# Loading the last expert's gate and up weights in one run ahead of the third gather, in an adaLN transformer layer with eight experts

## The chip, the cores and the metric

The kernel runs on the eight cores of one Trainium2 chip. Each core computes one of eight sequences; nothing is exchanged between cores. The metric is device time in microseconds of the slowest core. A core has TensorE (PE: matmuls and transposes), VectorE (DVE), ScalarE (ACT), GpSimd (POOL) and SyncE (SP), each with its own instruction stream, and 16 DMA engines. POOL and SP issue nearly all the transfers: SP plain ones, POOL those that convert fp32 to bf16 and the indirect ones (row gathers and scatter-adds).

## The reference, cut to what matters

```python
mod = (_silu(c) @ wmod).reshape(8, 6, 1, -1)           # sa, ca, ga, sb, cb, gb
h = _layernorm(x) * (1 + ca) + sa
x = x + ga * attention(h)                              # causal, 8 heads, 2 latent KV groups
h = _layernorm(x) * (1 + cb) + sb
x = x + gb * ffn(h)

# ffn, on 2048 tokens of 1024 features per core; H = 512, E = 8, top 2
shared = silu(xf @ W_shared_gate) * (xf @ W_shared_up) @ W_shared_down
probs = softmax(xf @ W_g)
topk_scores, topk_idx = top_k(probs, 2)
routed = sum over the two chosen experts e of
         score_e * ((silu(xf @ W_gate[e]) * (xf @ W_up[e])) @ W_down[e])
return shared + routed
```

## The kernel before

All engines run through one list of steps, `SCHED`, made by `schedule()`: each engine executes, in the order of that list, those steps that concern it, and semaphores join them. The list has an attention part, then 16 shared tiles (`shared_tile(t)`, t from 0 to 15, 128 tokens each, the shared expert), then 39 routed tiles (`routed_tile(t)`, t from 16 to 54; NT = 16, NR = 39). While the shared tiles run, the routing tables are computed: for each routed tile its expert, the rows to gather, where to add them and their weights.

A routed tile works so. POOL gathers 128 rows of normalised tokens from HBM into one of two buffers (`gather`, L792, step `gat`). PE transposes them (`x_transpose`, L1085, step `xt`), ACT copies them to `xT` (L1718). PE multiplies by gate and up (`gate`, `up`), ACT and DVE form the gated product (L1732, L1520), PE transposes it (L1147) and multiplies by down (`down`); all three products go through `expert_mm` (L1096 for routed tiles, L1092 for shared ones). DVE scales the result into `yb`, and POOL adds it to `y` in HBM by two indirect scatter-adds (`add_routed`, L810, step `dn`), each of which waits until the scatter of the tile before it to the same half has landed (`d_sc`). A gather is issued three tiles ahead, as soon as the transposes of two tiles before it are done (`p_xt`).

PE's order within a tile is: gate of t, transposes of the gated product of t - 1, up of t, transposes of the gathered rows of t + 1, down of t - 1. POOL's order is: gather of t + 3, then the scatters of t - 1.

All experts' weights stay in SBUF, in eight slots of six regions (two halves each of gate, up and down). `fetch` (L722) loads one region: 1 MiB of fp32 is read and 512 KB of bf16 written. There are nine experts with the shared one, so the shared expert's slot is used again for the last routed expert, number 7: `weights_last(q)` loads its six regions, step `w7`, q 0 to 3 the gate and up halves, q 4 and 5 the down halves. It waits for `p_dn` at 2 * NT, the last shared "down". In `schedule()` these six steps stand one by one behind every second routed tile. PE waits for all six only ahead of the gate of tile NT + 16 (`d_w7`); which expert a routed tile belongs to is read from the tables, and expert 7's tiles cannot come before that one.

Two other regions, the pages 8 and 23 (`loads((8, 23), UPP)`), hold the tables' scratch until the tables are done, and are loaded between the second and the third gather. The gathers, the weight loads and the scatters are all issued by POOL into the same software DMA queue (q0 of the page); SP's loads and stores go by another (q1).

Of the kernel before, what the change touches and what calls it, by code (L numbers as in the profile page):

```python
# [29 lines left out]
NT = T // 128  # L30
# [30 lines left out]
def held(region):  # L61

    s = region // 6
    return (E if s == 0 else s - 1), region % 6


def prep_rows(c):

    s = [("st", i) for i in range(4 * c, 4 * c + 4)] + [("rs", c)]
    return s + [("n1", i) for i in range(4 * c, 4 * c + 4)]  # L70


def prep_turn(c):
    return [("tr", c, q) for q in range(4)]


def prep_project(c):

    s = [("pj", c, 4, k) for k in range(4)] + [("k2", c)]
    s += [("pj", c, 0, k) for k in range(4)] + [("pj", c, 1, k) for k in range(4)] + [("kn", c)]  # L80
    s += [("pj", c, 2, k) for k in range(4)] + [("pj", c, 3, k) for k in range(4)] + [("q2", c)]
    s += [("pj", c, 5, k) for k in range(4)] + [("qn", c)]
    return s
# [8 lines left out]
def post_run(tiles):  # L92

    s = []
    for step in range(2 * len(tiles) + 5):
        for n, i in enumerate(tiles):
            k = step - 2 * n
            if 0 <= k < 5:
                s += post(i)[k]
    return s  # L100
# [13 lines left out]
def weave(main, extra):  # L114

    s, k = [], 0
    for n, x in enumerate(main):
        s.append(x)
        is_open = x[0] == "pj" and x[3] < 3
        while k < len(extra) * (n + 1) // len(main) and not (is_open and extra[k][0] in ("mr", "wo")):  # L120
            s.append(extra[k])
            k += 1
    return s + extra[k:]


def with_weights(s, w):

    return spread(s, w) if w else s


LOW, UPP = 0, 24


def loads(pages, half):

    return [("w", half, k) for k in pages if half or held(k) not in ((E, 4), (E, 5))]


def attention(c):

    s = []
    for u in range(units_to(c), units_to(c + 1)):
        s.append(("u", u))
        for back in (3,):
            v = u - back
            if v >= 0 and UNITS[v][2] == 4 * UNITS[v][0] + 3:
                s.append(("nz", UNITS[v][0], UNITS[v][1]))
    return s


def merge(units, pieces):

    heads = []
    for x in units:
        if x[0] == "u":
            heads.append([x])
        else:
            heads[-1].append(x)
    s, k = [], 0
    for n, h in enumerate(heads):  # L160
        s += h
        upto = len(pieces) * (n + 1) // len(heads)
        s += pieces[k:upto]
        k = upto
    return s
# [3 lines left out]
def merge_early(units, first, n, second):  # L169

    heads = []
    for x in units:
        if x[0] == "u":
            heads.append([x])
        else:
            heads[-1].append(x)
    cut = sum(len(h) for h in heads[:n])
    return merge(units[:cut], first) + merge(units[cut:], second)
# [13 lines left out]
def shared_tile(t, rest, sort):  # L192

    s = [("g", t)]
    if t:
        s.append(("at", t - 1))
    if t < 2:
        s += [("out", 12 + 2 * t, 0), ("out", 12 + 2 * t, 1), ("out", 13 + 2 * t, 0), ("out", 13 + 2 * t, 1)]
    if t < 4:
        s.append(("stat", 12 + t))  # L200
    s.append(("u2", t))
    if 3 < t + 4 < 8 and ORDER[t + 4] < KEPT:
        s.append(("lh", t + 4))
    if t < 4:
        s.append(("n", 12 + t))
        s += [("lh", b) for b in range(8) if ORDER[b] == 12 + t]
    s += sort[:1]
    if t + 1 < NT:
        s.append(("xt", t + 1))
    if 8 <= t + 3 < NT:  # L210
        s.append(("lh", t + 3))
    if 1 <= t < 5:
        s.append(("xr", 11 + t))
    s += sort[1:2]
    if t:
        s.append(("dn", t - 1))
    if 1 <= t < 5:
        s.append(("rt", 11 + t))
    s += sort[2:] + rest
    for b in LOADED[3:]:  # L220
        if t == max([b - 2] + [e + 1 for e in Y_PREV[b]]):
            s.append(("ly", b))
    return s


def routed_tile(t):

    s = [("g", t), ("at", t - 1), ("u2", t)]
    if t + 1 < NT + NR:
        s.append(("xt", t + 1))  # L230
    if t + 3 < NT + NR:
        s.append(("gat", t + 3))
    s.append(("dn", t - 1))
    return s


def schedule():

    s = [("ml", 0)] + [("lx", i) for i in range(4)] + [("ml", 1)] + [("lx", i) for i in range(4, 8)] + [("ml", 2)] + [("lx", i) for i in range(8, 12)]
    s += [("ml", 3)] + [("lx", i) for i in range(12, 16)] + [("ml", 4), ("ml", 5)]  # L240
    s += [("ma", 0, 0), ("wup", 0)] + [("ma", 0, k) for k in range(1, 8)] + [("mc", 0)]
    for dc in range(NDC + 1):
        if dc < NDC:
            s.append(("wqt", dc))
        if dc:
            s.append(("wqf", dc - 1))
    s += prep_rows(0) + [("ma", 1, k) for k in range(8)] + [("mc", 1)]
    sums = [[("ma", m, k) for k in range(8)] for m in range(6)]
    rows = [[("mr", m, 0), ("mr", m, 1)] for m in range(6)]
    fold = [("wo", g, d) for g in range(2) for d in range(2)]  # L250
    s += prep_turn(0) + weave(prep_project(0), prep_rows(1))
    s += prep_turn(1) + prep_project(1)[:5]


    f = weave(weave(prep_project(1)[5:], sums[2]), prep_rows(2))
    f = with_weights(f, [("lwo", h) for h in range(8)] + loads((15, 16, 17), UPP))
    s += merge_early(attention(0), f, 11, with_weights(rows[2] + fold, loads((16, 17), LOW)))

    f = weave(weave(prep_turn(2) + prep_project(2), sums[3] + rows[3]), prep_rows(3))
    f = with_weights(f, loads((18, 19), LOW) + loads((8, 9), LOW))  # L260
    s += merge_early(attention(1), f, 21, with_weights(sums[4] + rows[4], loads((10, 11), LOW)))

    f = weave(prep_turn(3) + prep_project(3), sums[5] + rows[5])
    f = with_weights(f, loads((12, 13, 14, 15), LOW) + loads((20, 21), LOW))
    f += [("ldx", 0), ("ldx", 1)] + with_weights(post_run(range(0, 3)), loads((22, 23), LOW) + loads((6, 14), UPP))
    s += merge(attention(2), f)

    f = with_weights(post_run(range(3, 12)), loads(range(8), LOW))
    w = [("lws", 0), ("lws", 1)]
    for n in range(8):  # L270
        w += [("wsd", n)] + ([("lws", n + 2)] if n < 6 else [])
    f = weave(f, w) + loads((12, 13), UPP) + [("ldx", 14), ("ldx", 15)]
    m = merge(attention(3), f)
    k = m.index(("n", 9)) + 1
    s += m[:k] + [("lh", 0), ("lh", 1), ("ly", 0), ("ly", 1), ("ly", 2)] + m[k:]
    s += [("pv", NU - 2), ("pv", NU - 1), ("nz", 3, 3), ("tail", 0), ("xt", 0)]
    s += [("lh", 2)] + loads((9, 1, 3, 2), UPP)
    rest = {1: loads((7, 10), UPP), 3: loads((11,), UPP), 5: loads((0, 18), UPP), 7: loads((19, 20), UPP),
            10: loads((21,), UPP), 13: [("s_f", 0)] + loads((4, 5, 22), UPP)}
    sort = {4: [("none", 0), ("none", 0), ("s_a", 0)], 5: [("s_b", 0)], 6: [("s_b", 1)],  # L280
            7: [("s_d", 0), ("s_c", 0), ("s_d", 1)], 8: [("s_d", 2)],
            9: [("hot", 0)], 10: [("hot", 1), ("map", 0)], 11: [("hot", 2), ("map", 1)], 12: [("hot", 3), ("map", 2)],
            13: [("none", 0), ("map", 3)]}
    for t in range(NT):
        s += shared_tile(t, rest.get(t, []), sort.get(t, []))
    s += [("gat", NT), ("gat", NT + 1)] + loads((8, 23), UPP) + [("xt", NT), ("gat", NT + 2)]
    last = [("w7", q) for q in range(6)]
    for t in range(NT, NT + NR):
        s += routed_tile(t)
        if (t - NT) % 2:  # L290
            s += last[:1]
            del last[:1]
    s += [("at", NT + NR - 1), ("dn", NT + NR - 1)]
    return s
# [20 lines left out]
def build_program():  # L315
# [43 lines left out]
    with ctx:  # L359
# [3 lines left out]
        def sem(name):  # L363
            return ctx.enter_context(nc.semaphore(name))
# [160 lines left out]
        p_xt, p_g, p_u, p_at, p_dn = sem("p_xt"), sem("p_g"), sem("p_u"), sem("p_at"), sem("p_dn")  # L525
# [18 lines left out]
        g_wsd, g_part = sem("g_wsd"), sem("g_part")  # L544

        SCHED = schedule()
        XB = banks(SCHED)

# [26 lines left out]
        with nc.Block() as block:  # L575
# [98 lines left out]
            def _(gpsimd):  # L674
# [47 lines left out]
                    gpsimd.dma_start(out=dst, in_=rows).then_inc(done, 16)  # L722

                def weights_last(q):
                    gpsimd.wait_ge(p_dn, 2 * NT)
                    fetch(q, 7, q)

                def weights(half, k):
# [1075 lines left out]
```

## Time and profile before

| | us |
|---|---|
| median of 3 runs | 764.33 (761.39 to 766.34) |
| the profiled execution, device time | 759.32 |
| its span, core 6 (slowest) | 757.8 |
| spans of the other cores | 748.6 to 755.9 |

| engine | busy us | share |
|---|---|---|
| PE | 577.7 | 76% |
| DVE | 381.9 | 50% |
| ACT | 319.1 | 42% |
| POOL | 263.7 | 35% |

The software DMA queue q0 takes 54.3% of the 16 engines' span, the hardware queue q1 30.0%. The mean granted TensorE clock of the cores is 0.892 to 0.915 of full speed. The routed stage begins at about 480 us and takes up the rest of the span.

How to read it: a busy share is an average over stages with different limits. What a change within one stage is worth is read from that stage, from what PE waits for there. The time from a DMA's issue to its landing contains the time it stood behind others in its queue.

### The profile page before, as it was taken

What the parts mean: (1) busy time and instruction counts of PE and PEld (TensorE: products, weight loads), DVE (VectorE), ACT (ScalarE), POOL (GpSimd) and SP (SyncE); (2) the same over time, 40 slices, a digit from 0 to 9 for tenths busy, and PEclk for the clock granted to TensorE, in tenths of its full rate; (3) what the DMA queues carried; (4) which work ended last, traced back from release to release, by engine and by line L of the source; (5) the groups of instructions that cost most, each with busy time, mean ns of one, the idle gap of its engine ahead of it and who ended that gap; (6) DMA issues with size and microseconds to landing.
All of it is one profiled execution on the core that took longest, in us unless ns stands there. A gap on an engine that the chain in (4) does not pass through costs nothing.

```text
span 757.8 us, 14466 instructions; the slowest of 8 cores (748.6 to 757.8 us)
## 1 busy us (share of the span) xinstructions
PE 577.7 (76%) x4007; PEld 277.4 (37%) x4067; DVE 381.9 (50%) x588; ACT 319.1 (42%) x428; POOL 263.7 (35%) x248
## 2 busy tenths in 40 slices
PE   0528576887886677766869999598887999999980
PEld 0415331331222222222445454354443455454430
DVE  4554387776346778862855765133232333333330
ACT  0252352675777477764225342132232333333320
POOL 3000525070000112213100243156665676766644
PEclk9999695796899899986989999799999999999996
DMA  9999559999930988999978998977889798888876
GB/s 224 243 315 333 86 136 202 243 243 222 229 113 29 185 233 237 220 259 240 185 203 170 241 261 184 222 144 124 132 133 162 109 133 130 143 131 128 118 101 87
DMA packets 51176, 137.04 MB, mean 181 GB/s; under 512 B 6912, under 2 KB 7392, under 8 KB 51104
## 3 DMA queue, kind: packets, MB, share of 16 engines
q0 software_dynamic: 26752, 62.42, 54.3%
q1 hardware_dynamic: 23040, 73.41, 30.0%
q8 instruction: 42, 0.69, 0.4%
q10 hardware_dynamic: 1312, 0.28, 0.2%
q14 instruction: 30, 0.25, 0.1%
HBM read 128.47 MB, written 39.32 MB: 221 GB/s over the span
## 4 chain that ended last, share of the span: by engine, by line
PE 41%; DMA 22%; issue 14%; DVE 9%; ACT 8%; POOL 3%; ACTq 1%; SPq 1%; DVEq 0%; POOLq 0%
DMA y<-yb,idx_s 12%; PE sp L1096 10%; ACT pT L1685 5%; PE sp L1092 5%; PE ps L1096 4%; PE sp L986 4%; DMA wm<-wmod 4%; PE ps L1092 3%; PE ps L1010 3%; PE ps L941 3%; DMA xg<-h_rows,idx_g 3%; DVE acc L1243 2%; PE ps L1085 2%; DMA identb<-c_identb 2%; POOL y L810 1%
## 5 line engine op out<-in xcount | busy, mean ns | idle before, releaser
L1685 ACT ACTIVATE pT<-sp 128x1024 bf16<-128x1024 f32 (+3 forms) x160 | 133.8, 894 | 74.4 <-PE sp L993 41.1
L810 POOL DMA_INDIRECT y<-yb,idx_s x78 | 123.2, 1579 | 85.0 <-DMA y<-yb,idx_s 53.1
L1096 PE MATMUL sp<-w_q,xT 128*128 x610 | 148.4, 382 | 5.7 <-issue 3.1
L1520 DVE TENSOR_TENSOR act_s<-sp,silu_s 128x512 bf16<-128x512 f32 x55 | 38.0, 691 | 157.9 <-PE sp L1096 135.0
L1718 ACT COPY xT<-ps 128x1024 bf16<-128x1024 bf16 x55 | 55.6, 1010 | 101.3 <-PE ps L1085 101.3
L1732 ACT ACTIVATE silu_s<-sp 128x512 bf16<-128x512 f32 x55 | 32.8, 597 | 142.7 <-PE sp L1096 106.2
L1096 PEld LDWEIGHTS sp<-w_q,xT 128*128 128x128 bf16 x624 | 59.7, 98 | 74.0 <-issue 20.9
L1539 DVE SCALAR_TENSOR_TENSOR yb<-ps,w_slot,gbv 128x512 f32<-128x512 f32 x78 | 58.6, 751 | 45.6 <-PE ps L1096 37.3
L986 PE MATMUL sp<-q_aug,k_aug 64*128 64x512 bf16 (+3 forms) x320 | 56.9, 396 | 27.9 <-ACT pT L1685 27.2
L1096 PE MATMUL ps<-w_q,actT 128*128 x300 | 73.8, 389 | 1.9 <-ACT actT L1724 1.1
L701 POOL TENSOR_TENSOR st_mv<-st_mv,lane_c 128x1 f32<-128x1 f32 x16 | 8.9, 558 | 184.1 <-DVE st_mv L1373 184.1
L1092 PE MATMUL sp<-w_q,xT 128*128 128x512 bf16 x248 | 60.6, 386 | 5.0 <-ACT xT L1718 4.5
L1243 DVE SCALAR_TENSOR_TENSOR acc<-wm,c_si,acc 128x1024 f32<-128x1024 f32 x42 | 55.3, 1318 | 9.3 <-DMA wm<-wmod 5.7
L1085 PE MATMUL ps<-identb,xg 128*128 128x128 bf16 x408 | 32.5, 225 | 27.8 <-DMA xg<-h_rows,idx_g 21.7
L792 POOL DMA_INDIRECT xg<-h_rows,idx_g x39 | 39.8, 1020 | 37.5 <-issue 26.2
L1010 PE MATMUL ps<-pT,va 128*32 128x512 bf16 (+3 forms) x320 | 50.6, 402 | 0.0
L1010 PE MATMUL ps<-pT,onesb 128*32 128x512 bf16 (+3 forms) x320 | 50.5, 402 | 0.0
L692 POOL TENSOR_TENSOR st_l<-st_l,lane_c 128x4 f32<-128x4 f32 x4 | 6.1, 1516 | 119.2 <-DVE st_l L1296 119.2
L1085 PEld LDWEIGHTS ps<-identb,xg 128*128 128x128 bf16 x408 | 28.7, 115 | 41.8 <-issue 32.9
L1096 PEld LDWEIGHTS ps<-w_q,actT 128*128 128x128 bf16 x312 | 29.8, 100 | 30.7 <-issue 4.5
L986 PEld LDWEIGHTS sp<-q_aug,k_aug 64*128 64x128 bf16 x320 | 15.1, 96 | 68.4 <-issue 66.9
L1092 PEld LDWEIGHTS sp<-w_q,xT 128*128 128x128 bf16 x256 | 24.0, 99 | 32.2 <-issue 8.5
(207 smaller groups left out, 783.8 us busy)
## 6 DMA issues: line engine op xcount, KB each, us to landing
wm<-wmod SPq DMA_DIRECT2D x48, 512.0 KB, 15.6
xr<-x SPq DMA_DIRECT2D x16, 512.0 KB, 20.1
w_q<-w_up POOLq DMA_DIRECT2D x16, 512.0 KB, 11.2
w_q<-w_down POOLq DMA_DIRECT2D x16, 512.0 KB, 13.9
w_q<-w_gate POOLq DMA_DIRECT2D x16, 512.0 KB, 11.6
xw<-x SPq DMA_DIRECT2D x16, 512.0 KB, 11.3
y<-xw SPq DMA_DIRECT2D x16, 512.0 KB, 8.1
yb<-y SPq DMA_DIRECT2D x12, 512.0 KB, 7.3
```

The costliest lines, as they stand in the source:

```text
L792: gpsimd.indirect_dma_start(xg[:, t % 2, :], None, d_h2[:, :], bass.IndirectOffsetOnAxis(ap=idx_g[:, r:r + 1], axis=0)).then_inc(d_xg[t % ...
L810: gpsimd.indirect_dma_start(dy_half[:, :], bass.IndirectOffsetOnAxis(ap=idx_s[:, dch, r:r + 1], axis=0), yb[:, r % 3, cols], None, compute ...
L986: last[v] = pe.matmul(sp[v % 2][:, hh, 0:w], k_aug[rows, 128 * j:128 * (j + 1)], q_aug[rows, c % 2, q0:q0 + w], start=True, stop=True)
L1010: t = pe.matmul(ps[zb][32 * n:32 * (n + 1), o:o + w], lhsT, pT[:, u % 4, n % 2, 0:w], start=(j == 0), stop=(j == 4 * c + 3), skip_group_ch ...
L1085: m = pe.transpose(psb[4][:, 128 * dc:128 * (dc + 1)], every_fourth(rows, dc), identb[:])
L1092: return pe.matmul(dst, lhsT, w_of(k, E), start=start, stop=stop)
L1096: m = pe.matmul(dst, lhsT, w_q[k // 4][:, bass.ds(o, HE)], start=start, stop=stop)
L1243: t = vec.scalar_tensor_tensor(acc[m][:], wm[:, k, 0:D], c_si32[:, k:k + 1], acc[m][:], ALU.mult, ALU.add)
L1520: vec.tensor_tensor(act_s[:], ps[1][:, :], silu_s[:], ALU.mult).then_inc(v_act, 1)
L1539: vec.scalar_tensor_tensor(yb[:, r % 3, cols], ps[6 + dch][:, :], w_slot[:, r:r + 1], gbv[:, cols], ALU.mult, ALU.mult).then_inc(v_y, 1)
L1685: act.activation(pT[:, u % 4, :, 0:w], sp[u % 2][:, :, 0:w], ACT.Exp).then_inc(a_exp, 1)
L1718: act.copy(xT[t % 2][:].rearrange("p a b -> p (a b)"), psb[4]).then_inc(a_xt, 1)
```

## The change

The list of steps is changed at one place, and one wait with it. The steps `w7` 0 to 3 (gate and up halves) stand now directly behind the two table pages and so ahead of the transposes of tile NT and of the third gather; they wait for `p_u` at NT, the last shared "up", in place of the last shared "down", since they overwrite only the shared expert's gate and up regions. The steps `w7` 4 and 5 (down halves) stay behind every second routed tile, now the first two such places.

```diff
-    s += [("gat", NT), ("gat", NT + 1)] + loads((8, 23), UPP) + [("xt", NT), ("gat", NT + 2)]
-    last = [("w7", q) for q in range(6)]
+    s += [("gat", NT), ("gat", NT + 1)] + loads((8, 23), UPP) + [("w7", q) for q in range(4)]
+    s += [("xt", NT), ("gat", NT + 2)]
+    last = [("w7", 4), ("w7", 5)]
     for t in range(NT, NT + NR):
         s += routed_tile(t)
         if (t - NT) % 2:
...
                 def weights_last(q):
-                    gpsimd.wait_ge(p_dn, 2 * NT)
+                    if q < 4:
+                        gpsimd.wait_ge(p_u, NT)
+                    else:
+                        gpsimd.wait_ge(p_dn, 2 * NT)
                     fetch(q, 7, q)
```

POOL's instructions of the kernel before, from the last shared tiles into the routed ones. L722 is a weight load, L792 a gather, L810 a scatter-add; `w_q` 43 and 44 are gate regions, 45 and 46 up, 47 and 48 down. The first L722 after the two gathers is the pair of table pages.

```order
97 L792 DMA xg<-h_rows,idx_g 128x1024 x2
98 L722 DMA w_q_48<-w_down 128x2x1024 x2
99 L792 DMA xg<-h_rows,idx_g 128x1024 x3
100 L810 DMA y<-yb,idx_s 4352x512 x2
101 L722 DMA w_q_43<-w_gate 128x2048
102 L792 DMA xg<-h_rows,idx_g 128x1024
103 L810 DMA y<-yb,idx_s 4352x512 x2
```

The same place of the kernel after, where the lines have moved by one to four: a load is L723, a gather L796, a scatter-add L814.

```order
97 L796 DMA xg<-h_rows,idx_g 128x1024 x2
98 L723 DMA w_q_48<-w_down 128x2x1024 x2
99 L723 DMA w_q_43<-w_gate 128x2048
100 L723 DMA w_q_44<-w_gate 128x2048
101 L723 DMA w_q_45<-w_up 128x2048
102 L723 DMA w_q_46<-w_up 128x2048
103 L796 DMA xg<-h_rows,idx_g 128x1024 x3
104 L814 DMA y<-yb,idx_s 4352x512 x2
105 L723 DMA w_q_47<-w_down 128x2x1024
```

Four loads stand now ahead of the third gather, and where the first gate half stood in the stream there is the first down half. The order of PE, DVE, ACT and SP is unchanged.

## Rows read from the trace of the kernel before

**Rows 1.** Page, part 1: busy time, share of the span, instructions of each engine.

```profile
PE 577.7 (76%) x4007; PEld 277.4 (37%) x4067; DVE 381.9 (50%) x588; ACT 319.1 (42%) x428; POOL 263.7 (35%) x248
```

**Rows 2.** PE's timeline: start, duration, line, operation, idle before it and its releaser.

```profile
479.87 1.01 PE L1085 MATMUL ps<-identb,xg 128*128 128x128 bf16 x8 [7.04 <-DMA xg<-h_rows,idx_g]
...
482.38 3.57 PE L1096 MATMUL sp<-w_q,xT 128*128 x8 [1.50 <-ACT xT L1718]
...
488.18 0.61 PE L1085 MATMUL ps<-identb,xg 128*128 128x128 bf16 x8
...
494.03 0.61 PE L1085 MATMUL ps<-identb,xg 128*128 128x128 bf16 x8
...
494.48 1.89 PE L1096 MATMUL ps<-w_q,actT 128*128 x8
...
531.86 0.61 PE L1085 MATMUL ps<-identb,xg 128*128 128x128 bf16 x8
...
541.50 1.02 PE L1085 MATMUL ps<-identb,xg 128*128 128x128 bf16 x8 [3.51 <-DMA xg<-h_rows,idx_g]
...
612.79 0.61 PE L1085 MATMUL ps<-identb,xg 128*128 128x128 bf16 x8
...
730.03 0.61 PE L1085 MATMUL ps<-identb,xg 128*128 128x128 bf16 x8 [0.59 <-DMA xg<-h_rows,idx_g]
```

**Rows 3.** Windows: busy us (count) of each engine, granted clock, DMA share, GB/s.

```profile
480.00:486.00 6.00, 4.50 (x19) 2.10 (x18) 0.00 (x0) 1.01 (x1) 1.02 (x1) 0.50 1.03 243
...
490.00:494.00 4.00, 3.95 (x22) 1.92 (x22) 1.14 (x2) 1.07 (x2) 0.56 (x1) 1.00 0.68 237
...
500.00:600.00 100.00, 86.31 (x496) 43.07 (x503) 30.87 (x43) 29.20 (x42) 60.65 (x47) 0.97 0.86 137
...
600.00:690.00 90.00, 88.25 (x529) 45.33 (x540) 32.71 (x45) 31.28 (x45) 61.28 (x44) 1.00 0.85 133
```

**Rows 4.** POOL's timeline, columns as in Rows 2.

```profile
470.37 1.58 POOL L722 DMA_DIRECT2D w_q<-w_down  x2
...
482.08 1.02 POOL L792 DMA_INDIRECT xg<-h_rows,idx_g  x1 [10.13 <-issue]
...
530.67 1.22 POOL L722 DMA_DIRECT2D w_q<-w_up  x1
...
532.19 1.04 POOL L792 DMA_INDIRECT xg<-h_rows,idx_g  x1 [0.30 <-issue]
```

**Rows 5.** Landing: load issued 530.67, gather 532.19, gather 482.08, all 39 gathers.

```profile
DMA to landing us min/median/max: 9.9/9.9/9.9
...
DMA to landing us min/median/max: 9.1/9.1/9.1
...
DMA to landing us min/median/max: 10.1/10.1/10.1
...
DMA to landing us min/median/max: 3.2/5.4/11.6
```

**Rows 6.** Landing: table pages issued 470.4 and 471.1; SyncE's last store, issued 491 to 492.

```profile
DMA to landing us min/median/max: 16.3/18.4/20.6
...
y<-yb SPq DMA_DIRECT2D x1, 512.0 KB, 3.0
```

**Rows 7.** Weight loads in two bursts, 351.3 to 354 and 164 to 170: issue and landing.

```profile
L722 POOL DMA_DIRECT2D w_q<-w_up x3: 530/530/544, 351.4 to 353.4; - x3
...
DMA to landing us min/median/max: 17.4/21.3/25.2
...
L722 POOL DMA_DIRECT2D w_q<-w_up x5: 533/558/567, 164.1 to 169.1; - x5
...
DMA to landing us min/median/max: 11.0/27.9/44.2
```

**Rows 8.** Waits, in total, times, longest: 500 to 600, then 600 to 690.

```profile
POOL y L810 <- DMA y<-yb,idx_s: 24.3, 10, 4.8
...
POOL y L810 <- DMA y<-yb,idx_s: 15.6, 14, 2.8
```


## The prediction

> **What bounds the kernel now.** I read the page first: TensorE (PE) is busy 76% of the profiled span, no other engine above 50% [rows 1]. The eight cores tell one story, so I work on core 6, the slowest.
>
> The change touches only the routed stage. The second view is therefore PE's timeline at line L1085, the transposes of a tile's gathered rows, once per routed tile. I call the tiles r0 to r38 (t = 16 + r). r0 starts at 479.87, after PE sat idle 7.04 us for its gather; r1 at 488.18, r2 at 494.03, r8 at 531.86, r9 at 541.50, r19 at 612.79, r38 at 730.03 [rows 2]. From r1 to r2 is 5.85 us, a tile's step when PE waits for nothing. From r2 to r19, 17 such steps would be 99.45 us; they took 118.76, an excess of 19.3 us. From r19 to r38, 19 steps would be 111.15 us and took 117.24: 6.1 us over, or 0.32 us a tile. So the excess lies where the six loads of expert 7 stand; the window table has PE busy 86.31 of 100 us from 500 to 600, and 88.25 of 90 from 600 to 690 [rows 3].
>
> The third view says why. GpSimd (POOL) issues one such load at 530.67 and the gather of r9 behind it at 532.19 [rows 4]. The load lands 9.9 us after its issue (540.6), the gather 9.1 us after its own (541.3) [rows 5], and PE, idle for 3.51 us, begins r9 at 541.50 [rows 2]. The quickest of all gathers lands in 3.2 us, the median one in 5.4 [rows 5]. So a transfer of this queue lands behind the one issued before it, and a load holds the gather behind it by some 4 to 6 us; PE's slack takes up a part and the rest is a stall.
>
> **The change, part by part.**
>
> *Four issues added ahead of the third gather.* POOL issues the two table pages from 470.37 on and is done at 471.95 [rows 4]. The new wait is for the last shared "up"; PE had finished all its shared work 7.04 us before 479.87, at 472.83 [rows 2], so the wait ends by then at the latest. An issue takes 0.53 us in an undisturbed burst [rows 7]: four take 2.1 us and end by 475. Queued behind them on POOL is the gather of r2, which waits for r0's transposes (479.87 plus 1.01) and is issued at 482.08 [rows 2, 4]. That wait hides the addition on POOL: 0 us. Without that cover it would be 2.1 us.
>
> *What they put in the queue ahead of that gather.* The second page, issued 0.8 us after the first at 471.1, lands 20.6 us later, at 491.7 [rows 6]. r2's gather, issued at 482.1, lands 10.1 us later, at 492.2 [rows 5]: 0.5 us behind the page. PE wants it at 494.03, so 1.8 us is all its slack. The four loads now come between the two. How long one occupies the queue at this place the trace of before doesn't show; I bound it by two bursts. Of four loads issued from 351.4 to 353.4 the first lands after 17.4 us (368.8), the last after 25.2 (378.6): three steps in 9.8 us, 3.3 each, beside light SyncE traffic. Of nine issued from 164.1 to 169.1, beside full SyncE traffic, the first lands at 175.1 and the last at 213.3: eight steps, 4.8 each [rows 7]. Here SyncE has only one store left, which lands 3.0 us after its issue at about 491.5 [rows 6]. So I go near the quiet row, 3.5 us a load, and add 1.0 us for the store's share. The last load lands at 491.7 + 14.0 + 1.0 = 506.7, the gather at 507.2. PE stalls from 494.03 until then: **13.2 us**. The gather of r3 is late as well, lands right behind, and costs nothing more. Bounds: four steps of 3.3 and nothing for the store give 505.4, a stall of 11.4; four of 4.8, traffic included, 511.4, a stall of 17.4.
>
> The Trainium skill (page "DMA: Bandwidth & Descriptors", section "Anatomy of one DMA — SWDGE (gpsimd) path") fits a transfer as some 2.0 us fixed plus its bytes over 436 GB/s. Each load reads 1 MiB of fp32, so with the fixed part overlapped an estimate from that page is 2.4 us a load; the stall would be 8.8 us, and the sum below -2.2 us in place of +2.2. Both bursts of this trace are slower than that page, so I don't use it.
>
> *The clock after that stall.* After the 7.04 us idle ahead of r0 the granted clock is 0.50 from 480 to 486 [rows 3]: the 1.2 GHz level, where r9's stretch and the rest run at 2.4. r0's transposes take 1.01 us in place of 0.61, the next group of eight 3.57 in place of 1.89 [rows 2]: **2.1 us** lost. Bounds: 0.4 us, if only the transposes are slow, and half of those 6 us, 3.0, if PE is busy throughout. The stall and its clock together cost 13.2 + 2.1 = 15.3 us (11.8 to 20.4).
>
> *Two loads stay in the stream*, expert 7's down halves, behind the scatters of r0 and of r2, where its first two gate halves stood. The delay up to r8 stays: 531.86 - 494.03 - 6 x 5.85 = 2.7 us. Upper bound: if all six loads cost alike, (19.3 - 3.5) / 6 = 2.6 us each, 5.3 for two.
>
> *Four loads leave the stream* (530.67 and later). From r8 to r19 lie 11 tiles; at the 0.32 us that load-free tiles still show, 3.5 us stay. Gain: 19.3 - 2.7 - 3.5 = **13.1 us**. Low bound 19.3 - 5.3 - 3.5 = 10.5; high bound, all 11 at 5.85, 16.6. It contains the 1.22 us that POOL spends on each issue inside the loop [rows 4], the held gathers, and the slow clock behind such stalls. What is late next when the loads are gone is the scatter chain, in which each scatter waits for the one before to land: POOL waits for it 24.3 us in 10 times from 500 to 600, but 15.6 us in 14 times from 600 to 690 [rows 8], and PE is busy 98% there. So without loads that chain goes at nearly PE's own pace.
>
> *Beyond r38* nothing is touched. The wait for all six loads ahead of r16's gate is met sooner than now, since the last is issued behind r2's scatters rather than behind r10's.
>
> **Sum:** +15.3 - 13.1 = **+2.2 us**. Against the execution's own 759.3 us that is 761.5. That execution lies 5.0 us below the median of the runs, 764.33, with which a measured time compares; there +2.2 is **766.5 us**. Bounds: 11.8 - 16.6 = -4.8 (759.5) and 20.4 - 10.5 = +9.9 (774.2). About 1% (7.6 us) is what a measurement of this kernel can tell from no change.
>
> **Rivals.**
>
> 1. *Slower: the queue drains at the loaded rate.* One mechanism, at r2's gather: all eight cores add four loads to a queue that is already full, each takes 4.8 us or more, and the slow clock lasts longer: 20.4 against a gain of 10.5 to 13.1, +7.3 to +9.9 us, 772 to 774. It decides from 4.9 us a load at the values taken elsewhere, from 4.0 if clock and gain are both at their bad ends. For it: the first page lands 16.3 us after 470.4, at 486.7, the second 5.0 us later [rows 6]. Against it: the DMA share is down to 0.68 from 490 to 494 [rows 3], so the rest of the traffic is over by then.
>
> 2. *Faster: the gather isn't held.* If the gather overtook the loads, or they drained before PE asks, only the gain would stand: -13.1 us, 751.2. To come out over 1% faster, a load has to take under 1.1 us at the gain taken, under 1.9 at its high end. For it: that share of 0.68, capacity that now lies idle. Against it: the gathers of r2 and r9 land 0.5 and 0.7 us behind the load ahead of them [rows 5, 6].
>
> 3. *The gain doesn't come.* If the scatter chain and not the loads set the pace up to r19, the stall is added and nothing comes back: +15.3, 779.6. [rows 8] speak against it.
>
> **How the numbers follow.** The bounded sum has 0.64, within 1% but for its upper edge; rival 1 has 0.20, rival 2 0.12, rival 3 0.04. So slower by over 1% is 0.24, faster 0.12, within 1% 0.64. The predicted time is the likeliest case's. The range, 757 to 775 us, takes in the sum's bounds and a little of what lies towards rival 2, and leaves out rival 2 and rival 3.
>
> **What would show it.** In the profile after: PE idle for 11 to 17 us ahead of r2's transposes (then L1089), ended by the gather, where now it isn't idle; four loads issued by 475; r2's gather landing some 25 us after its issue at 482; the granted clock at 0.5 for some microseconds behind that stall; then tiles of under 6.2 us on average from r8 to r19, with POOL no longer at loads there. Wrong would be: the gather landing before 500 (rival 2), a stall over 18 us (rival 1), r8 to r19 still over 75 us (rival 3), or the two loads left costing over 6 us together.

## The result and the profile after

| | us |
|---|---|
| before, median of 20 runs | 765.05 |
| after, median of 20 runs | 768.83 |
| ratio of after to before, 95% interval | 1.0046 (1.0027 to 1.0065) |
| profiled spans of the eight cores, after | 755.1 to 763.2 |

The change makes the kernel slower by 0.46%, 3.5 us of 765. Forecast were +2.2 us, a time of 766.5 and "within 1%". The ratio compares fast executions only, without the two of after at 802.6 and 811.0 us, in which the cores of one die ran at a lower clock, so it differs a little from that of the two medians.

The page of after, slowest core 4, part 1. PE is busy 5 us more than in [rows 1], but its count is 4067 matmuls against 4007 for the same work, so most of that is records missing in the trace of before (a second profile of before, with all 4067, has PE at 584.5 us); the other engines are as they were:

```profile
PE 582.7 (76%) x4067; PEld 276.9 (36%) x4067; DVE 382.8 (50%) x588; ACT 319.2 (42%) x428; POOL 262.5 (34%) x248
```

**The new stall.** I read it on core 0, where the trace has all landings of this place. POOL's timeline (columns as in [rows 2]) has the two gathers, the two table pages and the four loads in a row, then the third gather:

```profile
469.96 0.99 POOL L796 DMA_INDIRECT xg<-h_rows,idx_g  x1 [0.30 <-issue]
470.95 1.58 POOL L723 DMA_DIRECT2D w_q<-w_down  x2
472.71 1.11 POOL L723 DMA_DIRECT2D w_q<-w_gate  x2 [0.18 <-issue]
473.80 1.09 POOL L723 DMA_DIRECT2D w_q<-w_up  x2
482.39 1.01 POOL L796 DMA_INDIRECT xg<-h_rows,idx_g  x1 [7.51 <-PE ps L1089]
```

The four issues end at 474.9, 7.5 us before the gather, which waits for r0's transposes as before. The landings of the two table pages (core 0, issued 471.0 and 471.7), of the four loads (issued 472.7 to 474.3) and of that gather (issued 482.4):

```profile
DMA to landing us min/median/max: 17.4/19.2/21.0
...
DMA to landing us min/median/max: 23.3/28.5/32.3
...
DMA to landing us min/median/max: 24.8/24.8/24.8
```

The second page lands at 492.7, the first load at 496.0, the last at 474.3 + 32.3 = 506.6, so three steps in 10.6 us, 3.5 us each. The gather lands at 507.2, 0.6 us behind the last load, where it was 0.5 us behind the table page in [rows 5, 6]. PE's timeline on that core:

```profile
489.00 0.61 PE L1089 MATMUL ps<-identb,xg 128*128 128x128 bf16 x8
...
507.47 1.02 PE L1089 MATMUL ps<-identb,xg 128*128 128x128 bf16 x8 [12.46 <-DMA xg<-h_rows,idx_g]
508.28 3.49 PE L1100 MATMUL ps<-w_q,actT 128*128 x8
...
515.29 0.61 PE L1089 MATMUL ps<-identb,xg 128*128 128x128 bf16 x8
```

r1 to r2 is 18.5 us in place of the 5.85 of [rows 2], and r2 to r3 is 7.8, since the first groups go at half speed (3.49 in place of 1.89).

**What came back.** The window table of the slowest core (4), then the scatter waits of 500 to 600 and of 600 to 690:

```profile
508.00:512.00 4.00, 4.00 (x16) 1.84 (x15) 0.75 (x1) 1.01 (x1) 0.95 (x1) 0.50 0.15 36
...
500.00:600.00 100.00, 88.46 (x523) 44.63 (x524) 32.21 (x44) 30.21 (x43) 57.15 (x43) 0.93 0.82 130
600.00:690.00 90.00, 87.89 (x536) 44.74 (x535) 31.52 (x44) 31.22 (x45) 62.01 (x45) 1.00 0.86 130
```

```profile
POOL y L814 <- DMA y<-yb,idx_s: 12.5, 8, 4.6
...
POOL y L814 <- DMA y<-yb,idx_s: 9.5, 10, 1.2
```

PE loads weights 524 times from 500 to 600 against 503 in [rows 3], so it does 4% more work there, although 7.9 us of the stall lie in that stretch. Its busy time, 88.46 us against 86.31, contains the slow clock. POOL's waits for scatters from 500 to 600 fall from 24.3 us in [rows 8] to 12.5, but those are two different cores: in the mean of eight they fall from 27.3 and 24.0 in the two profiles of before to 15.5 and 16.9 in those of after, and from 600 to 690, where both kernels issue the same transfers, they stay (14.7 and 16.0, then 15.4 and 16.7). The granted clock is 0.50 behind the stall.

**One table for all kernels.** Core by core the stalls fall on different tiles, so I took from PE's timeline of each of the eight cores the start of every routed tile's transposes, subtracted the unhindered step of 5.85 us a tile, and averaged over the cores. "r1 to r5" holds a run's stall and the slow clock behind it.

| kernel | r1 to r5 | r5 to r8 | r8 to r19 | r19 to r38 | r1 to r38 |
|---|---|---|---|---|---|
| before | 0.0 | 3.9 | 15.0 | 5.1 | 24.1 |
| before, second profile | 0.1 | 2.1 | 14.1 | 8.8 | 25.2 |
| after | 14.7 | 1.7 | 3.5 | 8.2 | 28.1 |
| after, second profile | 15.8 | 2.0 | 2.4 | 8.0 | 28.2 |
| no run (two loads left) | 0.1 | 3.9 | 3.6 | 6.3 | 14.0 |
| no loads at all | 0.2 | 0.4 | 1.8 | 3.8 | 6.1 |
| two ahead of the third gather | 8.5 | 1.1 | 9.7 | 7.6 | 26.9 |
| run behind the third gather | 11.4 | 0.3 | 2.3 | 8.3 | 22.3 |
| the same, second profile | 10.5 | 0.2 | 2.7 | 8.8 | 22.2 |
| run behind the fourth gather | 7.2 | 3.7 | 2.6 | 8.6 | 22.0 |
| two behind the third gather | 3.4 | 5.6 | 8.1 | 8.5 | 25.6 |
| all six behind the fourth | 14.0 | 0.5 | 4.5 | 6.8 | 25.8 |

From r38 to the end of the span every one of them takes 26.9 to 27.8 us, so that part is untouched. The last column of after lies 3.6 us above the mean of the two of before (28.2 - 24.6), close to the measured 3.5 us. So close an agreement is in part luck: the two profiles of before differ by 3.7 us beyond r19 alone.

### The profile page after: what moved, and what is told of

It reads as the page before. It is cut to its first block, busy times and chain, and to the rows that moved or that the text cites. A ratio compares the mean times of both kernels' runs of the same rounds, so it can differ in the third digit from the quotient of the medians.

```text
span 763.2 us, 14526 instructions; the slowest of 8 cores (755.1 to 763.2 us)
## 1 busy us (share of the span) xinstructions
PE 582.7 (76%) x4067; PEld 276.9 (36%) x4067; DVE 382.8 (50%) x588; ACT 319.2 (42%) x428; POOL 262.5 (34%) x248
## 4 chain that ended last, share of the span: by engine, by line
PE 35%; DMA 27%; issue 14%; DVE 9%; ACT 8%; POOL 3%; SPq 1%; ACTq 1%; DVEq 0%; POOLq 0%
DMA y<-yb,idx_s 13%; DMA xg<-h_rows,idx_g 8%; PE sp L1096 5%; ACT pT L1689 5%; PE sp L1100 4%; PE sp L990 4%; DMA wm<-wmod 3%; PE ps L1100 3%; PE ps L1014 3%; PE ps L945 3%; PE ps L1096 3%; POOL y L814 2%; DVE acc L1247 2%; PE ps L1089 2%; DMA identb<-c_identb 2%
## 5 line engine op out<-in xcount | busy, mean ns | idle before, releaser
L1100 PE MATMUL sp<-w_q,xT 128*128 x624 | 150.5, 385 | 6.8 <-issue 5.0
L814 POOL DMA_INDIRECT y<-yb,idx_s x78 | 122.5, 1570 | 78.4 <-DMA y<-yb,idx_s 40.1
L1100 PEld LDWEIGHTS sp<-w_q,xT 128*128 128x128 bf16 x624 | 59.9, 99 | 76.9 <-issue 24.8
L1100 PE MATMUL ps<-w_q,actT 128*128 x312 | 75.4, 385 | 1.1 <-issue 1.1
L796 POOL DMA_INDIRECT xg<-h_rows,idx_g x39 | 39.6, 1016 | 47.8 <-PE ps L1089 31.9
L1089 PE MATMUL ps<-identb,xg 128*128 128x128 bf16 x408 | 32.3, 224 | 29.0 <-DMA xg<-h_rows,idx_g 22.9
```

The lines of the kernel that those rows point to most:

```text
L796: gpsimd.indirect_dma_start(xg[:, t % 2, :], None, d_h2[:, :], bass.IndirectOffsetOnAxis(ap=idx_g[:, r:r + 1], axis=0)).then_inc(d_xg[t % ...
L814: gpsimd.indirect_dma_start(dy_half[:, :], bass.IndirectOffsetOnAxis(ap=idx_s[:, dch, r:r + 1], axis=0), yb[:, r % 3, cols], None, compute ...
L1089: m = pe.transpose(psb[4][:, 128 * dc:128 * (dc + 1)], every_fourth(rows, dc), identb[:])
L1100: m = pe.matmul(dst, lhsT, w_q[k // 4][:, bass.ds(o, HE)], start=start, stop=stop)
```

## The experiments

Ratios are to the kernel before on the same chip, with their 95% intervals.

**The gain alone, and the floor.** `e3_no_run` is after without the run, `e4_no_loads` also without the two loads left.

```diff
-    s += [("gat", NT), ("gat", NT + 1)] + loads((8, 23), UPP) + [("w7", q) for q in range(4)]
+    s += [("gat", NT), ("gat", NT + 1)] + loads((8, 23), UPP)
...
-                        pe.wait_ge(d_w7, 6 * 16)
+                        pe.wait_ge(d_w7, 2 * 16)
```

and for `e4_no_loads` in addition `last = []` and no wait for `d_w7`.

> Kernel after without the run of four loads: expert 7's gate and up halves are never loaded (its tiles use the shared expert's), the two down halves stay behind r0's and r2's scatters; PE waits for two loads ahead of r16. This is the gain of the change alone, without its price. My theory (loads hold the gathers behind them): no stall ahead of r2, r2 to r8 some 3 us over the step of 5.85 us a tile, r8 to r19 some 3.5 us over; 13.1 us faster than before (10.5 to 16.6), so a ratio near 0.983, and about 15 us faster than the kernel after. Rival (the scatter chain sets the pace up to r19): r2 to r19 keeps most of the 19.3 us of excess, ratio above 0.995.

> None of expert 7's six loads is issued (its tiles use the shared expert's slot), PE doesn't wait for them. Floor for any placing of the six. My theory: the two loads left in the stream cost 2.7 us (up to 5.3), so 15.8 us faster than before (up to 18), ratio near 0.979, and r2 to r19 over the step by the 0.32 us a tile that load-free tiles show, 5.4 us. Rival: as the run without the four loads, ratio above 0.995.

Measured, with four executions each: 0.9829 (0.9762 to 0.9895) and 0.9746 (0.9675 to 0.9817). PE's timeline of `e3_no_run`, core 0, r1, r2 and the first tile that waits:

```profile
485.85 0.61 PE L1089 MATMUL ps<-identb,xg 128*128 128x128 bf16 x8
491.70 0.61 PE L1089 MATMUL ps<-identb,xg 128*128 128x128 bf16 x8
...
523.35 0.61 PE L1089 MATMUL ps<-identb,xg 128*128 128x128 bf16 x8 [2.21 <-DMA xg<-h_rows,idx_g]
```

No stall at r2, and r8 to r19 falls from 14 to 15 us to 3.6. The gain of four loads gone is 13.1 us by the ratio (0.0171 x 765, with an interval of 8.0 to 18.2), the figure that was forecast, and 10.6 by the table (24.6 - 14.0). Rival 3 (the scatter chain sets the pace) is out. From the two ratios the run's own price is (1.0046 - 0.9829) x 765 = 16.6 us, with some 5 us of uncertainty either way; from the table 14.2 (28.2 - 14.0). The forecast 15.3 lies between. Without any load the kernel is 19.4 us faster (0.0254 x 765), 3.2 us for each of six; by the table 18.5 us, 3.1 each. That is more than the 15.8 I expected: the two loads that I let stay cost some 5 to 8 us together, not 2.7, since some of their delay falls beyond r8. By the table it is 5.3 us up to r19 and 7.9 up to r38; the last 2.6 are less than the 3.7 by which two profiles of before differ beyond r19, so they are not shown to come from the loads.

**The dose.** `e5_two_ahead` puts two loads ahead of the third gather and four into the stream; `after_again` is after on the same chip.

```diff
-    s += [("gat", NT), ("gat", NT + 1)] + loads((8, 23), UPP) + [("w7", q) for q in range(4)]
+    s += [("gat", NT), ("gat", NT + 1)] + loads((8, 23), UPP) + [("w7", q) for q in range(2)]
...
-    last = [("w7", 4), ("w7", 5)]
+    last = [("w7", q) for q in (2, 3, 4, 5)]
```

> Two of expert 7's loads ahead of the third gather, four behind every second tile. Nothing left out. If the stall is the queue's time, two loads fewer shorten it by two steps of 3.5 us: 5 to 6 us idle ahead of r2 in place of 12.3, still with some slow clock. But two more loads stand in the stream at 3.4 to 3.8 us each. So 7 us less and some 7 us more: within 3 us of the kernel after, ratio 0.998 to 1.006. Rival (a stall of one size whatever stands ahead): 12 us ahead of r2, ratio 1.012 or above.

> The kernel after, unchanged, on the chip of the three that follow, so that they can be set against it: ratio to before near 1.005, r2's transposes some 12 us late, then some 2.4 us lost before r3. It also tells whether the 3 us that the first profile of after loses more than before beyond r19 come again; if they were chance, r19 to r38 is 5 us over the step as in before.

Measured: 1.0025 (0.9995 to 1.0054) and 1.0026 (0.9985 to 1.0067). Both intervals take in 1, so on this chip neither kernel is shown to be slower than before; what the dose shows is read from the traces. PE's timeline of `e5_two_ahead`, core 0, r1 and r2:

```profile
491.45 0.61 PE L1089 MATMUL ps<-identb,xg 128*128 128x128 bf16 x8
504.08 1.02 PE L1089 MATMUL ps<-identb,xg 128*128 128x128 bf16 x8 [6.62 <-DMA xg<-h_rows,idx_g]
```

r1 to r2 alone is over the step by 0.0 us with no load ahead, 6.2 with two, and 12.3 and 13.6 with four (means of eight cores). Two loads more make the stall 6.7 us longer, 3.4 a load. The first two cost 3.1 a load only because PE's slack takes up a part: on the eight cores where the two profiles of before show this landing, the gather lands from 0.2 us after to 4.4 us before PE wants it, 2.4 before in the mean (1.8 on core 6). So the landing itself moves by some 8.6 us with two loads ahead and some 15 to 16 with four, the held store's share included. The stall is queue time and grows with the loads ahead. What two loads fewer give back at r2, they take in the stream (r8 to r19 at 9.7 us).

**The place.** The same run one or two gathers later, all six in one run, or two loads only:

```diff
     s += [("gat", NT), ("gat", NT + 1)] + loads((8, 23), UPP)
+    s += [("xt", NT), ("gat", NT + 2)] + [("w7", q) for q in range(4)]
```

is `e1_run_behind_third`; with `range(2)` there and `last = [("w7", q) for q in (2, 3, 4, 5)]` it is `e7_two_behind_third`. And

```diff
         s += routed_tile(t)
+        if t == NT:
+            s += [("w7", q) for q in range(4)]
```

is `e2_run_behind_fourth`; with `range(6)` there and `last = []` it is `e10_all_six`.

> Kernel after with the run of four loads moved one place, behind the third gather (r2's) and so ahead of the fourth (r3's). Nothing left out. If a gather lands behind the loads issued ahead of it, r2's gather lands 10 us after its issue as before, no stall at r2; r3's, issued near 490, lands when the four loads are through, near 507 on core 6's clock of before, 7 us after PE wants it (499.9). So a stall of 7 to 8 us in place of 12 to 13: 5.9 us faster than the kernel after, 2 us faster than before, ratio near 0.997. Rival (gathers aren't held by loads, the stall at r2 has another cause such as POOL's issue): stall at r2 unchanged, ratio near 1.005.

> Kernel after with the run of four loads behind the fourth gather (r3's), issued near 490.6, ahead of r4's gather. Nothing left out. If loads hold only what is behind them: the queue is empty of loads by 493, r3's gather lands in some 3 us, the four loads land from 495 to 507, r4's gather (issued 495.4) at 507.5, and PE wants it at 505.7: a stall of 2 us or less, with the first scatters held for some 8 us but without a wait of PE behind them. So nearly the whole gain stays: 9 to 13 us faster than before, ratio 0.983 to 0.988. Rival (the held scatters build up a lag of POOL that PE pays later, as behind single loads in the stream): r4 to r10 lose 6 us or more, ratio 0.993 or above.

Measured: 0.9946 (0.9914 to 0.9977) and 0.993 (0.9896 to 0.9964). `e1`, PE's timeline of core 0, r2 and r3:

```profile
497.29 0.61 PE L1089 MATMUL ps<-identb,xg 128*128 128x128 bf16 x8
511.16 1.02 PE L1089 MATMUL ps<-identb,xg 128*128 128x128 bf16 x8 [7.81 <-DMA xg<-h_rows,idx_g]
```

The stall has moved from r2 to r3, to exactly the first gather behind the run, and is 7.81 us (8.4 in the mean of eight cores), as expected; r2 doesn't wait on this core. In `e2` the stall moves on to r4, but it is 6.35 us on core 2, and 5.1 in the mean of eight, where 2 or less were expected; the ratio too missed the 0.983 to 0.988 named. Its rows: the SyncE store issued between 493 and 500 (the last shared tile's); on POOL r4's gather and the first scatter; that gather's landing; and r4 on PE:

```profile
y<-yb SPq DMA_DIRECT2D x1, 512.0 KB, 11.7
```

```profile
499.17 1.01 POOL L798 DMA_INDIRECT xg<-h_rows,idx_g  x1 [2.60 <-PE ps L1091]
508.00 1.65 POOL L816 DMA_INDIRECT y<-yb,idx_s  x1 [7.82 <-issue]
```

```profile
DMA to landing us min/median/max: 16.7/16.7/16.7
```

```profile
516.12 1.02 PE L1091 MATMUL ps<-identb,xg 128*128 128x128 bf16 x8 [6.35 <-DMA xg<-h_rows,idx_g]
```

That store takes 11.7 us beside the loads where it took 3.0 [rows 6], and lands at 506.9. The first scatter waits by the code for all shared stores, so POOL stands still until 508.00 with the gathers of r5 and on behind it; and r4's gather lands 16.7 us after its issue. My expectation had taken the scatters to be held for 8 us without a cost to PE. The ratio is the one its rival named, and r4 to r10 lose 5.9 us where the rival had 6 or more. That POOL's lag is the cause is not shown, though: r5 to r8 lose 3.7 us in `e2` against 0.3 in `e1`, but 3.9 in `e3_no_run` too, where the same two loads stand in the stream and no run holds the scatters.

> Two of expert 7's loads behind the third gather (r2's), ahead of the fourth (r3's), four behind every second tile. Nothing left out. The fourth gather has 7 us of slack in before (lands 492.9, wanted at 499.9), which is two steps of 3.5 us: no stall or under 1 us at r3. Four loads stay in the stream, the first two at some 2 us each and the other two at some 3.8: r1 to r38 some 6 to 8 us shorter than before, ratio 0.990 to 0.993. Rival (six loads cost their 3.4 us each wherever they stand in the routed stage, since its queue is nearly full throughout): ratio above 0.997.

Measured: 1.002 (0.999 to 1.005). This expectation fell, and its rival holds. The two loads are nearly hidden at r3 (0.60 us of idle time on core 0, 0.8 in the mean of eight), yet what follows pays: r5 to r8 5.6 us, against 3.9 and 2.1 in before, and r1 to r38 25.6 us, no less than before. PE's timeline, core 0, r5, r7 and r9, every second tile:

```profile
514.64 0.61 PE L1089 MATMUL ps<-identb,xg 128*128 128x128 bf16 x8 [1.09 <-DMA xg<-h_rows,idx_g]
...
529.94 0.61 PE L1089 MATMUL ps<-identb,xg 128*128 128x128 bf16 x8 [2.26 <-DMA xg<-h_rows,idx_g]
...
545.02 0.61 PE L1089 MATMUL ps<-identb,xg 128*128 128x128 bf16 x8 [1.51 <-DMA xg<-h_rows,idx_g]
```

> The run of four loads behind the third gather once more, with more rounds, since it looked faster than both kernels. Nothing left out. Theory from its first profile (r1 to r38 1.8 us under before, its stall 8.8 us at r3): ratio 0.992 to 0.998 to before. Rival (its first result was chance, every place costs the same): ratio 0.998 to 1.002.

> All six of expert 7's loads in one run behind the fourth gather, none in the stream. Nothing left out. If a load costs its 3.5 us of queue time wherever it stands in the routed stage: the stall at r4 grows from 5.1 to some 12 us, the 5.6 us that two loads cost in the stream go, and the sum of r1 to r38 is within 2 us of the run of four at that place (ratio 0.991 to 0.998). If single loads in the stream cost more than their queue time (POOL held, scatters late), the run wins: ratio under 0.990.

Measured: 0.9961 (0.9937 to 0.9985) and 1.0 (0.9966 to 1.0033). The run behind the third gather is faster than before by 0.4% to 0.5% in two measurements apart, and so beats both kernels; against after it is 0.9935 on the same chip (0.9961 over 1.0026). All six in one run is no better than before, outside the 0.991 to 0.998 expected, and 3.7 us above the run of four at that place in the table, where 2 were expected. Single loads in the stream are not dearer than a run, then, and the rival of that expectation (a ratio under 0.990) is out.

**The clock.** 46, then 58 matmuls of 128x512 that nothing reads, added on PE ahead of r2's transposes in the kernel after (here 58):

```diff
+                        if t == NT + 2:
+                            for n in range(58):
+                                pe.matmul(ps[3][:, :], identb[:], xT[(t - 1) % 2][:].rearrange("p a b -> p (a b)")[:, 0:512],
+                                          start=True, stop=True)
                         pe.wait_ge(d_xg[t % 2], 16 * ((t - NT) // 2 + 1))
```

> The kernel after with 46 matmuls of 128x512 added on PE ahead of r2's transposes, into a bank that nothing reads; at 0.216 us each they take 9.9 us of a stall of 12 us. Nothing left out. If the 2.4 us lost between r2 and r3 are the low clock after PE's idle time, they go: the granted clock stays at 1.0, r2 to r3 takes 5.9 us, and the kernel is 2 to 2.5 us faster than the kernel after (ratio to before 1.001 to 1.003). Rival (they come from something else behind the stall, such as the gathers in a row): r2 to r3 still takes over 8 us.

> The kernel after with 58 matmuls of 128x512 added ahead of r2's transposes in place of 46 (12.5 us in place of 9.9), since 46 left PE idle for some 4 us and the clock still fell. Nothing left out. If the 2 us lost between r2 and r3 are the low clock after idle time, cores that idle under 1 us behind the added matmuls keep the granted clock at 1.0 and take 5.9 us from r2 to r3. Rival (something else behind the stall): r2 to r3 takes about 8 us on them too.

The 46 did not settle it: 3.85 us of idle time stayed on core 0, and r2 to r3 still took 8.7 us there. The whole was 1.0051 (1.0014 to 1.0088). PE's timeline of core 0, first with 46:

```profile
496.21 10.09 PE L1087 MATMUL sp<-xT,identb 128*128 128x512 bf16 x46
510.16 1.01 PE L1093 MATMUL ps<-identb,xg 128*128 128x128 bf16 x8 [3.85 <-DMA xg<-h_rows,idx_g]
...
518.86 0.61 PE L1093 MATMUL ps<-identb,xg 128*128 128x128 bf16 x8
```

then with 58:

```profile
496.98 12.68 PE L1087 MATMUL sp<-xT,identb 128*128 128x512 bf16 x58
509.49 0.61 PE L1093 MATMUL ps<-identb,xg 128*128 128x128 bf16 x8
515.34 0.61 PE L1093 MATMUL ps<-identb,xg 128*128 128x128 bf16 x8
```

With no idle time left the transposes take 0.61 us instead of 1.02, and r2 to r3 is 5.85. Over the eight cores r2 to r3 is 0.6 us above the step, where after has 2.3 and 2.0. So some 1.6 us of the 2.2 behind the stall are the low clock. The rest is mostly not: on seven of the eight cores the granted clock is 1.00 from 505 to 516, and five of those still lose 0.4 to 0.7 us. On core 5, where PE idled on for 1.94 us, the clock falls to 0.50 again and r2 to r3 takes 7.5 us. The windows of core 7, which loses 0.65 us, and of core 5 (columns as in [rows 3]):

```profile
505.00:516.00 11.00, 10.26 (x58) 4.92 (x57) 1.50 (x2) 2.08 (x3) 4.16 (x4) 1.00 0.48 109
...
509.00:511.00 2.00, 2.00 (x6) 0.70 (x5) 0.95 (x2) 0.03 (x1) 0.89 (x2) 0.50 0.31 78
```

As a remedy the 46 gave nothing measurable, and the 58 were only profiled, once (769.79 us).

**Was the profile of before typical?**

> The kernel before, unchanged, for a second profile. Its first one is 5 us below its median, and it alone of all these kernels with loads spends 5 us over the step from r19 to r38, where the others spend 6 to 9. Theory: that was chance, and this profile has 7 to 9 us there, with r2 to r19 again near 19 us. Rival: the change really costs 3 us beyond r19, and this profile has 5 us there again.

Its profile spends 8.8 us over the step from r19 to r38, where the others with loads spend 6.3 to 9.6. So the 5.1 us of the first one are a matter of the execution, not of the kernel. Its excess from r2 to r19 is 16.3 us, against 18.9 (both means of eight cores).

## Why the prediction was right, and where it was off

- *Four issues hidden on POOL, no wait for the last "up".* Right: they end at 474.9 on core 0, the gather is issued at 482.4. One reading behind it was wrong: PE had not finished all its shared work at 472.83. The last shared "down" runs on core 6 of before only behind r1's transposes:

```profile
488.63 1.89 PE L1092 MATMUL ps<-w_q,actT 128*128 128x512 bf16 x8
```

  Only the last shared "up" was done by then. With the old wait, for the last "down", the four loads, and the gather behind them on POOL, would have been held until some 490.
- *The gather lands behind the run.* Right: 0.6 us behind the last load. It was issued at 482.4 and landed 24.8 us later (some 25 were named). The place of the stall follows the run (`e1`) and its size follows the number of loads (`e5`, `e3`). The rule of the Trainium skill on this point (page "DMA: Bandwidth & Descriptors", section "Two DMAs through the same engine are not ordered") is that within one queue of one engine descriptors start in order, though a later one can complete while the writes of an earlier one are still under way. The landings shown here, 0.6 us behind the last load and 0.5 us behind the page, agree with the order of starts.
- *3.5 us a load and 1.0 for the store; stall 13.2 us.* 3.5 us between landings on core 0; stalls of 12.3 and 13.6 us as means. On core 0 the last load lands 13.9 us behind the second page, where 15.0 were named: the 3.5 us a load had the store's share in them, and the added 1.0 doesn't show. The store itself was held far more than that, 9.3 us where it took 3.0 in [rows 6] (core 0, issued at 492.2):

```profile
y<-yb SPq DMA_DIRECT2D x1, 512.0 KB, 9.3
```

  An estimate from the fit of the Trainium skill (page "DMA: Bandwidth & Descriptors", section "Anatomy of one DMA — SWDGE (gpsimd) path"), 2.4 us a load, would have made the stall 8.8. The 12.3 to 13.6 us measured decide against it here. Rival 1 (4.8 us a load or more) and rival 2 (a gather that isn't held) are out by the same landings.
- *Clock, 2.1 us.* 2.3 and 2.0 from r2 to r3; most of it shown to be the clock by `e9_warm_longer`. That r9's stretch ran at 2.4 GHz was misread: its transposes take 1.02 us in [rows 2], and behind their 3.51 us of idle time the granted clock of that core is down too (columns as in [rows 3]):

```profile
541.00:545.00 4.00, 3.50 (x15) 1.82 (x16) 0.67 (x1) 1.01 (x1) 1.58 (x1) 0.57 0.51 125
```

  The 2.1 us don't rest on it; the full-speed values, 0.61 and 1.89, come from r1 and r2.
- *Two loads left cost 2.7 us.* Under-sized: it comes out past the prediction's own sign of being wrong, "over 6 us together", though not firmly. Without the run, r5 to r8 alone shows 3.9 us (`e3_no_run`); all tiles together give 7.9 by the table (14.0 - 6.1) and 6.3 by the ratios (0.0083 x 765, an interval that takes in 0), and 2.6 of the 7.9 lie beyond r19, where profiles scatter by more. I had counted only the delay up to r8. In after, r5 to r8 shows 1.7 and 2.0: the stall ahead of it hides some 2 us of this delay, which the prediction had no term for.
- *Gain 13.1 us.* 13.1 by `e3`'s ratio (interval 8.0 to 18.2), 10.6 by the table (24.6 - 14.0). The excess from r2 to r19 that it was taken from, 19.3 us on one core, is 18.9 and 16.3 as a mean of eight in the two profiles of before. The gain isn't touched by the item above, since the two loads stood in the stream in both kernels.
- *Beyond r19 0.32 us a tile.* Under-sized too: in the kernels with all six loads it is 0.40 to 0.50, but for 0.36 in `e10_all_six` and 0.27 in the first profile of before. It rested on one core of that profile. Without any load it is 0.20 (`e4_no_loads`); why the loads still show so far behind them stays open.
- *Sum +2.2 us.* Measured +3.5 us (2.1 to 5.0). The mechanism was right on both sides, a stall of queue time at r2 and shorter tiles behind r8. The sizes were less so, and their errors partly cancel: by the table the gain was taken 2.5 us too large (13.1 for 10.6) and the price 1.1 too large (15.3 for 14.2). That the sum comes within 1.3 us is in part luck.

## What to carry to other kernels

Where a queue is nearly full (here the DMA share is 0.82 to 0.86 from 500 to 690 us), a transfer costs about its queue time wherever it stands: by the table, with one or two profiles each, over the floor without loads, the six loads of 3.5 us cost 18 to 22 us in five orders and 16 us in two, and regrouping them mostly chose which tile pays. Before a run of loads is put ahead of a transfer that someone waits for, add up the slack of that transfer and of the next ones: here, on core 6, 1.8 us ahead of the third gather and 7 us ahead of the fourth. That difference is why the same run one place later is 0.6% to 0.9% faster (5.9 us by the table). And look at what else shares the engines with the run: a plain store that a later step waits for can be held as well.

## What the runs showed of the hardware that I had not expected

A 512 KB store on SyncE's own queue took 11.7 us to land beside four weight loads on POOL's queue, against 3.0 us without them ([rows 6]), so separate queues did not keep them apart; in the kernel after it took 9.3 to 10.3 us on all eight cores. PE idle for 3.85 us behind 10 us of dense matmuls was enough to bring the following transposes to 1.01 us. On core 2 of the same run (`e6_warm`) 0.83 us of idle time was not, and the granted clock stayed at 1.00. On core 5, after 1.88 us, the transposes still took 0.61 us, but the clock fell to 0.50 behind them. Transposes and clock of core 2, then of core 5:

```profile
508.91 0.61 PE L1093 MATMUL ps<-identb,xg 128*128 128x128 bf16 x8 [0.83 <-DMA xg<-h_rows,idx_g]
511.00:513.00 2.00, 1.51 (x8) 0.68 (x7) 1.00 (x2) 0.00 (x0) 1.13 (x2) 1.00 0.39 80
...
508.58 0.61 PE L1093 MATMUL ps<-identb,xg 128*128 128x128 bf16 x8 [1.88 <-DMA xg<-h_rows,idx_g]
511.00:513.00 2.00, 2.00 (x6) 0.59 (x5) 0.85 (x2) 0.00 (x0) 1.07 (x1) 0.50 0.51 131
```
